# A constant 512-column bf16 matmul in each step of causal attention

## The edit

A tile of 512 columns of ones is set up once. In every step of every slot, ahead of the first of the two score tiles, TensorE multiplies it with the bf16 identity into the first bank of the half of `ps_scores` that this score tile then overwrites. Nothing reads the product.

```diff
@@ -1357,6 +1357,7 @@
         later = sb("later", [P, P], BF16)
+        steady = sb("steady", [P, BANK], BF16)
         ident_short = sb("ident_short", [P, P], BF16)
@@ -1388,7 +1389,7 @@
-        FILLS = 10
+        FILLS = 11
@@ -1482,9 +1483,10 @@
                 nc.gpsimd.memset(later[:, :], 0.0).then_inc(fills_set, 1)
+                nc.gpsimd.memset(steady[:, :], 1.0).then_inc(fills_set, 1)
                 pool.wait_ge(ident_loaded, 16)
                 nc.gpsimd.tensor_copy(ident_short[:, :], ident[:, :]).then_inc(fills_set, 1)
-                pool.wait_ge(fills_set, 7)
+                pool.wait_ge(fills_set, 8)
@@ -1520,6 +1522,8 @@
                     pe.wait_ge(reduced.sem, reduced.after(it, item - 2))
                     wide = (t + 1) * P
+                    if j == 0:
+                        nc.tensor.matmul(ps_scores[:, 0, 0:BANK], ident_short[:, :], steady[:, :], start=True, stop=True)
                     rows = slice(64 * j, 64 * j + TERM_ROWS)
```

## What the kernel has to compute

```python
def attention(x, wq, wk, wv, wo):
    B, S, _ = x.shape
    q = (x @ wq.T).reshape(B, S, NUM_HEADS, DK)
    k = (x @ wk.T).reshape(B, S, NUM_HEADS, DK)
    v = (x @ wv.T).reshape(B, S, NUM_HEADS, DK)
    scores = jnp.einsum('bqhd,bkhd->bhqk', q, k) / jnp.sqrt(jnp.float32(DK))
    causal = jnp.tril(jnp.ones((S, S), dtype=bool))
    scores = jnp.where(causal, scores, jnp.float32(-1000000000.0))
    p = jax.nn.softmax(scores, axis=-1)
    o = jnp.einsum('bhqk,bkhd->bqhd', p, v).reshape(B, S, D_MODEL)
    return o @ wo.T
```

## The kernel as it stood

| | before |
|---|---|
| time, median of 3 runs | 5153.2 us (5150.55 to 5160.57) |
| profiled execution, its time | 5140.9 us |
| profiled execution, its span | 5139.0 us |
| TensorE busy, share of the span | 4527.8 us, 88% |
| VectorE busy | 2757.1 us, 54% |
| ScalarE busy | 2429.0 us, 47% |
| GpSimd busy | 2041.5 us, 40% |
| score matmuls, line 1526 | 334.5 us, first at 2449.7, last at 3593.3 us |

### Profiler output for the unedited kernel

The page is one execution under the profiler, slowest core; times in us unless marked ns, Lnnn a source line. Parts: engine busy times, 40 slices in busy tenths (PEclk is TensorE's granted clock), DMA queues, the critical chain, the costliest instruction groups (busy, mean ns, idle before and its releaser), DMA issues. The chain is left out here.

```text
span 5139.0 us, 86937 instructions
## 1 busy us (share of the span) xinstructions
PE 4527.8 (88%) x25280; PEld 2589.0 (50%) x25280; DVE 2757.1 (54%) x5552; ACT 2429.0 (47%) x3873; POOL 2041.5 (40%) x1276
## 2 busy tenths in 40 slices
PE   7747999999999999487799999999699999999799
PEld 3324555555555555354333333333456566655587
DVE  8757777777777777454444544544333343333100
ACT  2226898888889888222244444444222222222000
POOL 6539999999999999221000000000100000000021
PEclk9878999999999999798677777777799999999655
DMA  4542222222222212376323333332310111100352
GB/s 138 173 154 73 76 68 76 65 72 68 78 74 64 69 41 66 99 221 186 86 77 83 87 82 81 85 84 74 89 38 29 32 38 35 38 25 14 98 134 57
DMA packets 438967, 413.97 MB, mean 81 GB/s; under 512 B 236979, under 2 KB 343629, under 8 KB 435818
## 3 DMA queue, kind: packets, MB, share of 16 engines
q1 hardware_dynamic: 432202, 396.63, 27.2%
q0 software_dynamic: 6688, 16.41, 1.3%
HBM read 276.51 MB, written 136.05 MB: 80 GB/s over the span
## 5 line engine op out<-in xcount | busy, mean ns | idle before, releaser
L335 DVE CUSTOM_DVE_ANT_0 first_negated<-first_ps_scores,first_masks 128x1024 f32<-128x1024 f32 x768 | 934.7, 1222 | 379.0 <-PE first_ps_scores L248 223.3
L387 ACT ACTIVATE first_probs<-first_negated,first_row_min 128x1024 f32<-128x1024 f32 x768 | 905.5, 1179 | 155.2 <-DVE first_row_min L335 155.1
L260 PE MATMUL first_ps_probs_t<-first_ident,first_probs 128*128 128x128 f32 x6144 | 827.2, 278 | 109.8 <-ACT first_probs L387 57.6
L1626 DVE CUSTOM_DVE_ANT_0 pd_negated<-pd_ps_scores,pd_masks 128x128 f32<-128x128 f32 (+7 forms) x768 | 559.1, 756 | 603.1 <-PE pd_ps_scores L1526 597.9
L260 PEld LDWEIGHTS first_ps_probs_t<-first_ident,first_probs 128*128 128x128 f32 x6144 | 695.8, 142 | 363.0 <-issue 198.0
L898 POOL TENSOR_TENSOR lepe_total<-lepe_total,lepe_product 96x1024 f32<-96x1024 f32 x360 | 865.8, 2405 | 2.2
L1646 ACT ACTIVATE pd_weights<-pd_ps_ring 128x512 f32<-128x512 f32 x864 | 469.0, 594 | 623.2 <-PE pd_ps_ring L1551 621.0
L888 POOL TENSOR_TENSOR lepe_product<-lepe_image,lepe_weights 96x1024 f32<-96x1024 f32 x360 | 698.9, 1943 | 25.9
L396 ACT COPY first_probs_t<-first_ps_probs_t 128x512 f32<-128x512 f32 x1152 | 644.6, 598 | 100.4 <-PE first_ps_probs_t L260 100.3
L248 PE MATMUL first_ps_scores<-first_keys,first_queries 96*128 96x512 bf16 x1536 | 465.3, 384 | 65.5 <-DMA first_keys<-split_k 60.6
L1498 POOL CAST pd_shift<-pd_row_min 128x16 fp32r<-128x16 f32 x48 | 9.4, 196 | 1129.5 <-PE pd_ps_ring L1551 620.0
(11 more groups left out here) (188 smaller groups left out, 5514.8 us busy)
## 6 DMA issues: line engine op xcount, KB each, us to landing
first_masks<-mask SPq DMA_DIRECT2D x96, 512.0 KB, 7.7
pf_w_in<-w_gate_up SPq DMA_DIRECT2D x32, 696.0 KB
split_k<-pa_parts SPq DMA_DIRECT2D x96, 192.0 KB
first_queries<-split_q SPq DMA_DIRECT2D x96, 192.0 KB, 2.6
first_keys<-split_k SPq DMA_DIRECT2D x96, 192.0 KB, 2.7
q_parts<-pc_parts SPq DMA_DIRECT2D x16, 768.0 KB
k_parts<-pc_parts SPq DMA_DIRECT2D x16, 768.0 KB
pd_k_one<-k_parts SPq DMA_DIRECT2D x96, 128.0 KB
```

The source lines that it names most:

```text
L260: tr = nc.tensor.transpose(ps_probs_t[:, h % RING, (b - first) * P:(b - first + 1) * P], probs[:, i % 2, b * P:(b + 1) * P], ident[:, :])
L335: nc.vector.tensor_tensor_reduce(negated[:, i % 2, 0:wide], ps_scores[:, i % 2, 0:wide], added, -1.0, 3.0e38, ALU.add, ALU.min, row_min[:, ...
L387: nc.scalar.activation(probs[:, i % 2, 0:wide], negated[:, i % 2, 0:wide], ACT.Exp, bias=row_min[:, i % items:i % items + 1], scale=-1.0). ...
L1626: nc.vector.tensor_tensor_reduce(negated[:, i % 2, 0:wide], ps_scores[:, i % 2, 0:wide], masks[:, SEQ - wide:], -1.0, 3.0e38, ALU.add, ALU ...
```

## On the chip

Change in run time: +1.3%.

| | before | after |
|---|---|---|
| time, median of 3 runs | 5153.2 us | 5236.67 us (5217.86 to 5243.74) |
| ratio to before, 95% interval | | 1.0132 (1.0088 to 1.0177) |
| span of the profiled execution, after the fastest of its three | 5139.0 us | 5216.3 us |
| first to last score matmul | 2449.6 to 3593.3 us | 2456.2 to 3674.4 us |
| TensorE busy | 4527.8 us | 4620.6 us |

The kernel is 1.3% slower. From its first to its last score matmul the causal phase took 1143.7 us before and 1218.2 us after, 74.5 us more of the 77.3 us by which the spans differ; the rest lies ahead of the phase and behind it.

A forecast was written before the change was run, and what follows sets the result against it. TensorE was taken to bound the causal phase, 48 slots of mean 23.89 us, 1147 us. All slots fast at 20.7 us give 994 us, 153 less: 5000 us; with a few slow stretches 5015 us, range 4975 to 5170.

The forecast's parts named there:

- What bounds the phase: Causal phase: TensorE sets the pace, busy 185.84 of 200 us, against 96.66 for VectorE and 85.81 for ScalarE.
- The cost of the added matmul: Each of eight 512-column matmuls in a slot costs about 0.25 us at full clock, 0.5 us at half.
- What the waits take in: Of at most 2.0 us added to a fast slot, waits of 0.57 and 0.76 us hide say 0.4 us.
- The step that the added activity prevents most falls of the clock: Causal phase: full-array matmuls keep the clock up; all 48 slots fast at 20.7 us give 994 us, 153 us less.
- The reading of the slow slot: Kernel before: the 28.67 us slot runs almost wholly at clock 0.50, the next, 19.11 us, at 1.00.
- The unspoken step behind it: Clock before, mean 0.73 in the causal phase, treated as able to rise or alternate as before; no lower clock considered.
- near its turning point: Clock before rises by itself once per two slots, so extra activity should prevent most falls.
- The strongest way to the other side: Clock alternates as before; 384 added matmuls at mean 0.375 us add up to 144 us, ending about 5285 us; slower 0.18.
- the two cases: Forecast of 5015 us with a few slow stretches left, and about 5285 us with the clock alternating as before.

## Afterwards

### Why the prediction was wrong

The prediction was 5015 us, in a range of 4975 to 5170; the kernel takes 5236.67 us, against 5153.2 before. The main cause: the eight added matmuls lengthen every slot on TensorE, the engine that sets the pace, by 2 to 4 us, and the clock, which was to stay up nearly throughout in return, rose only from a mean of 0.74 to 0.80.

- **What bounds the phase: right.** TensorE is busy for 94% of the phase after the change; the other engines merely wait longer for it, with unchanged busy times.
- **The cost of the added matmul: too low.** The prediction took 0.25 us at the full clock and 0.5 us at half, from two others that lasted 0.50 us together. From the start of one to the start of the score matmul behind it, it is 0.32 and 0.53 us.
- **What the waits take in: about right.** The prediction allowed 0.4 us in a slot for what TensorE's waits would hide. One wait, of 0.57 us, is gone; the two of 0.72 and 0.75 us stayed; the added matmul stands behind the first of them and not in it. A slot at the full clock is then 19.11 + 8 x 0.32 - 0.57 = 21.1 us, an estimate, 0.4 us over the predicted 20.7.
- **The step that the added activity prevents most falls of the clock: this one failed.** After the change the clock is still down in about 40% of the phase, in stretches of 3.5, 7 and 10 us, in place of 24 us up and 24 us down before. That using more rows of the array helps was right: with the same 512 columns through 32 rows of the array in place of 128, equally long, the clock was 0.53 and the time 5612.45 us, 376 us more. A second full matmul in each step raised the clock to 0.84, still not to 1.00, and the time to 5273.4 us.
- **The reading of the slow slot: a little off.** The prediction had it "almost wholly" at half clock, but the clock is down for 24 of its 28.67 us; the mean of a slow and a fast slot, 23.89 us, is not touched by this.
- **The unspoken step behind it: that the clock before was a floor.** The prediction read the regular change, one slow slot and one fast, as a sign that the clock was "near its turning point", from which more activity can only lift it. It was a rhythm of the loop and the clock together, two slots to a period of 47.8 us, with half of the time at the full clock. With a 16-column matmul in each step, 0.12 us each and hardly any activity, a slot fell into a rhythm of its own, 30.72 us long with the clock at 0.55, and the kernel took 5459.65 us. With that matmul once in a slot the period stayed 47.78 us and the time the same (ratio 1.0016, 0.9998 to 1.0034). And with the full 512-column matmul in only the first and the last step of a slot, one execution ran in two rhythms with the same instructions: 18 slots at 26.17 us each with the clock at 0.70, then 16 slots at 30.72 us each with the clock at 0.56. The changed kernel settles in a rhythm too, two slots to 51.20 us with the clock at 0.80. How much of its 83 us the change of rhythm costs or saves is not shown, as no version has the added columns and the old rhythm.

The sum can be put together from measured slots; it is an estimate. A slot at the full clock takes 19.11 us before and, by the estimate above, 21.1 us after. One wholly at half clock took 34.72 us in the version with 32 rows, whose added matmuls last equally long; without them it would be 34.72 - 8 x 0.53 = 30.5 us. A mean clock of 0.74 means up for 48% of the time, and 0.80 for 60%. In one us the kernel before then does 0.48/19.11 + 0.52/30.5 of a slot, so a slot takes 23.7 us (measured 23.89), and the kernel after does 0.60/21.1 + 0.40/34.7, so a slot takes 25.0 us (measured 25.38 over the phase). With the added matmuls and the clock as before it would be 26.5 us. Over 48 slots the columns thus cost about 134 us and the higher clock gives back about 72 us, a loss of 62 us where the phase lost 74.5 us. To break even the clock would have had to be up for about 70% of the time; up throughout, the phase would take 48 x 21.1 = 1013 us, 131 us less than before.

The strongest way to the other side was given as 5285 us, with the clock alternating as before, and a chance of 0.18 for slower. The outcome lies between the two cases, nearer that one.

The Trainium skill, "TensorE: Matmul & The Clock Gate", Part 1, "What's actually happening", says that the clock's ratio is set by how busy the engine has been recently, and its two states are half and full rate. The traces agree on the two levels: every granted clock in them is 0.50 or 1.00, and the values between are means. By occupancy alone the rule does not hold here: before the change TensorE had an instruction in it for 23.71 of 24.00 us and the clock stayed at 0.50 (1.2 GHz), and 128 rows against 32 at equal duration made 0.80 against 0.53.

What stays open: why exactly a fall or a rise comes where it does. My idea that the falls hang on TensorE's two pauses of 0.7 us was not borne out: with full matmuls only in the two steps around them the clock was 0.63 and the kernel took 5410.5 us. That the rhythm can set the clock at unchanged work is shown by the execution with two rhythms. That the small matmul of 16 columns lowers the clock through the length of the slot, and not through another property, is only suggested; a version that lengthens a slot by other means than a matmul was not tried.

### What to carry to other kernels

A mean clock between the two levels may be a rhythm between the kernel's loop and the clock: list the clock by stretches over several turns of the loop before reckoning with it, and allow for a change of a few per cent in the length of a turn moving the clock more than it moves the work: here under 50 us of 16-column matmuls cost 301 us. Warming matmuls pay only if they lift the share of time at the full clock by enough: work out first where they break even (here at about 70%, and 60% was reached). Placed behind a wait they fill nothing of it; whether they would pay inside the pauses was not tried. A TensorE that is never idle is not thereby at the full clock.

### What the runs showed that I had not expected

- Among the versions with a full-array matmul in each step, more added work was faster: 5459.65 us with 16 columns, 5335.44 us with 128 and 5236.67 us with 512; only with twice 512 did the time rise again, to 5273.4 us. All were slower than the 5153.2 us without it.
- The loop and the clock keep step. Two slots took 47.78 us both in the kernel before and with one 16-column matmul added to each slot, and divided nearly alike (26.57 + 21.21 and 26.44 + 21.34 us).
- The same instructions can run in two rhythms within one execution, 26.17 or 30.72 us for a slot, with nothing changed in the kernel between them.
- A matmul of 16 columns with the full array occupies 0.12 us at half clock until the next one starts, one of 128 columns 0.16 us at the full clock.
